# A two-layer attention and feed-forward kernel: the first feed-forward's token halves run half a block apart

## The edit

The two halves of the feed-forward are put half a block apart on all engines: `up`, `turn` (transposes) and `add_down` are issued for one half while the other is elsewhere in the block. The banks that hold the sum for `h` are opened once by `rows_transposed`, as products with the identity, and stay open over the three blocks, so that the product of the identity with `h` in each block is gone; the down biases are added up beforehand. The up bias is put in its bank by a bf16 product of three bf16 parts of the bias with a selecting matrix, over 96 rows.

The fp4 weights get tiles of their own and are quantized on VectorE inside attention 0, one step in each of the sequences 0 to 5, between the two maxima of the next sequence; GpSimd (POOL) scales them there. The context rows are transposed inside the last sequence of attention 0, and the value products are placed one pair of sequences at a time between the last transposes and projection; their bias sums stand between the steps of the last rows on VectorE. The rows of half 0 are transposed before the last rows are normalized. The VectorE loop over sequences is unrolled.

```diff
-        w4 = big1[:, 10528:10528 + NWG]
-        w4q = big2[:, 7632:7632 + NWG]
+        w4 = sb("w4", [P, NWG])
+        w4q = sb("w4q", [P, NWG])
...
-        q_tmp = [big1[:, 7168 + NWG * i:7168 + NWG * (i + 1)] for i in range(3)]
+        q_tmp = [sb(f"q_tmp{i}", [P, NWG]) for i in range(3)]
...
-            pool.wait_ge(A.input_ready, count(B - 1))
-            pool.wait_ge(y_powed, count(3))
-            nc.gpsimd.memset(w4[FF - 2 * P:P, 0:6 * D].rearrange("p (k c i) -> p k c i", k=2, c=3)[:, :, 2, :], 0.0)\
-                .then_inc(w4_zero, 1)
-            pool.wait_ge(w4_zero, 1)
-            with pool.Fori(5, B) as t:
-                pow_x(t - 2)
-                pow_y(t - 1)
-            pool.wait_ge(A.mixed, count(B - 1, 1, 2))
+            pow_x(3)
+            pow_y(4)
+            pow_x(4)
+            pow_y(5)
+            pool.wait_ge(w4_levels, 1)
+            levels_scaled(nc.gpsimd, w4q, NWG, sc4[0]).then_inc(w4q_rdy, 1)
+            pool.wait_ge(A.mixed, count(3, 1, 2))
...
-            pool.wait_ge(w4_levels, 1)
-            levels_scaled(nc.gpsimd, w4q, NWG, sc4[0]).then_inc(w4q_rdy, 1)
...
-            attend0(B - 1, 1, True, False)
+            exponentials0(B - 1, 0, maskcol[:, B - 1:B])
+            exponentials0(B - 1, 1, 0.0)
+            outT0(B - 2)
+            act.wait_ge(ctxT_ps, 1)
+            for g in range(2):
+                last = nc.scalar.activation(ctxT[:, g * 512:(g + 1) * 512], banks[2 + g], ACT.Copy)
+            last.then_inc(ctxT_rdy, 1)
+            save_y(B - 2)
             outT0(B - 1)
             save_y(B - 1)
...
             for blk in range(3):
                 for g in range(2):
                     n = 2 * blk + g + 1
                     act.wait_ge(upT_ps, n)
                     nc.scalar.activation(gT[g], banks[4 + g], ACT.Gelu, bias=vcol[:, R_BETA + blk:R_BETA + blk + 1],
                                          scale=vcol[:, R_GAMMA + blk:R_GAMMA + blk + 1]).then_inc(gelu, 1)
-                for g in range(2):
-                    act.wait_ge(down_ps, 2 * blk + g + 1)
+                    act.wait_ge(down_ps, n)
                     nc.scalar.activation(hT[:, g * 512:(g + 1) * 512], banks[6 + g], ACT.Identity,
                                          bias=vcol[:, R_BIAS + 2 * blk + 1:R_BIAS + 2 * blk + 2]).then_inc(h_ready, 1)
                 upper(blk)
...
+            def w4_step(t):
+
+                if t == 0:
+                    dve.wait_ge(ld["fp4"], 16 * 5)
+                    amax(w4, NWG)
+                elif t == 1:
+                    inverse_scales(NWG, sc4[0])
+                elif t == 2:
+                    ratios(w4, NWG)
+                elif t == 3:
+                    steps(NWG)
+                elif t == 4:
+                    link(nc.vector.tensor_tensor(q_tmp[2][:, :], q_tmp[0][:, :], q_tmp[1][:, :], ALU.add))
+                elif t == 5:
+                    nc.vector.tensor_tensor(q_tmp[2][:, :], q_tmp[2][:, :], q_tmp[1][:, :], ALU.subtract)\
+                        .then_inc(w4_levels, 1)
...
                     x_rows_normed(t - 2, par)
+                w4_step(t)
                 maximum0(t + 1, 1 - par, 1)
...
+            def bias_operands():
+
+                part = lambda v, k: v[32 * k:32 * k + NLIN, :]
+                link(nc.vector.tensor_copy(part(bias_parts, 0), vec_rows[0:NLIN, :]))
+                link(nc.vector.tensor_tensor(part(bias_rest, 1), vec_rows[0:NLIN, :], part(bias_parts, 0), ALU.subtract))
+                link(nc.vector.tensor_copy(part(bias_parts, 1), part(bias_rest, 1)))
+                link(nc.vector.tensor_tensor(part(bias_rest, 2), part(bias_rest, 1), part(bias_parts, 1), ALU.subtract))
+                nc.vector.tensor_copy(part(bias_parts, 2), part(bias_rest, 2))
+                link(nc.vector.tensor_reduce(
+                    bias_row[:, :], ident.rearrange("p (r c two) -> p c r two", r=4, two=2)[:, 0:3, :, 0], axis=AX.X,
+                    op=ALU.add))
+                nc.vector.tensor_tensor(vcol[:, R_BIAS + 3:R_BIAS + 4], vcol[:, R_BIAS + 1:R_BIAS + 2],
+                                        vcol[:, R_BIAS + 3:R_BIAS + 4], ALU.add)
+                link(nc.vector.tensor_copy(bias_hot[:, :, :], bias_row[:, :].unsqueeze(2).broadcast_to([P, 3, P])))
+                link(nc.vector.tensor_tensor(vcol[:, R_BIAS + 5:R_BIAS + 6], vcol[:, R_BIAS + 3:R_BIAS + 4],
+                                             vcol[:, R_BIAS + 5:R_BIAS + 6], ALU.add))
...
-            dve.wait_ge(ld["bc"], 64)
-            attend0_vecs(1, 1, 1)
-            with dve.Fori(1, B // 2 - 1) as i:
-                attend0_vecs(2 * i, 0, 2)
-                attend0_vecs(2 * i + 1, 1, 2)
-            attend0_vecs(B - 2, 0, 2)
+            dve.wait_ge(ld["bc"], 16)
+            bias_operands()
+            for t in range(1, B - 1):
+                attend0_vecs(t, t % 2, min(t, 2))
...
             t, par = B - 1, (B - 1) % 2
             rows_after(t - 2, par)
-            dve.wait_ge(ld["fp4"], 16 * 5)
-
-            def last_outputs():
-                x_rows_normed(t - 2, par)
-                rows_before(t - 1, 1 - par)
-                divide(A, t, 0, DH0)
-                divide(A, t, 1, DH0)
-
-            quantize_levels(w4, NWG, sc4[0], last_outputs).then_inc(w4_levels, 1)
+            x_rows_normed(t - 2, par)
+            rows_before(t - 1, 1 - par)
             rows_after(t - 1, 1 - par)
+            divide(A, t, 0, DH0)
+            divide(A, t, 1, DH0)
             x_rows_normed(t - 1, 1 - par)
-            rows_before(t, par)
-            rows_after(t, par)
-            x_rows_normed(t, par)
-
-            dve.wait_ge(v1_ones, 1)
-            for k in range(4):
+
+            def add_v1_bias(k):
                 dve.wait_ge(v1_ps, k + 1)
                 last = nc.vector.tensor_tensor(
                     v1[:, 2 * k:2 * k + 2, :, 0:H * V1].rearrange("p b c (h n) -> p (b c) h n", n=V1)[:, :, :, 0:DH1],
-                    banks[4 + k].rearrange("p (c h d) -> p c h d", c=4, d=DH1),
+                    banks[V1_BANK[k]].rearrange("p (c h d) -> p c h d", c=4, d=DH1),
                     bc[:, BC_BVA:BC_BVA + 2, :].rearrange("p c (h d) -> p c h d", d=DH1).unsqueeze(1)
                     .broadcast_to([P, 2, 2, H, DH1]), ALU.add)
                 last.then_inc(v1_rdy, 1)
 
-
+            dve.wait_ge(v1_ones, 1)
+            add_v1_bias(0)
+            add_v1_bias(1)
+            rows_before(t, par)
+            add_v1_bias(2)
+            rows_after(t, par)
+            add_v1_bias(3)
+            x_rows_normed(t, par)
...
             for blk in range(3):
                 for g in range(2):
                     n = 2 * blk + g + 1
+                    rows = banks[2 + g].rearrange("p (t d) -> p t d", d=D)
                     dve.wait_ge(up_ps, n)
-                    moments(banks[2 + g].rearrange("p (t d) -> p t d", d=D), 4 * g, 4)
-                for g in range(2):
-                    n = 2 * blk + g + 1
-                    rows = banks[2 + g].rearrange("p (t d) -> p t d", d=D)
+                    moments(rows, 4 * g, 4)
+                    if g == 0:
+                        rotation_straight(blk)
+                    else:
+                        rotation_turned(blk)
                     if n > 2:
                         dve.wait_ge(upT_ps, n - 2)
                     normalized(2 + n, yn[g].rearrange("p (t d) -> p t d", d=D), rows, 4 * g, 4).then_inc(up_norm, 1)
-                rotation(blk)
 
             for g in range(2):
+                rows = banks[2 + g].rearrange("p (t d) -> p t d", d=D)
                 dve.wait_ge(hrows_ps, g + 1)
-                moments(banks[2 + g].rearrange("p (t d) -> p t d", d=D), 4 * g, 4)
-            for g in range(2):
-                normalized(9 + g, rows_n[:, 4 * g:4 * g + 4, :],
-                           banks[2 + g].rearrange("p (t d) -> p t d", d=D), 4 * g, 4)\
-                    .then_inc(rows_ready, 1)
+                moments(rows, 4 * g, 4)
+                normalized(9 + g, rows_n[:, 4 * g:4 * g + 4, :], rows, 4 * g, 4).then_inc(rows_ready, 1)
...
+            def context_transposes():
+                pe.wait_ge(A.expd, count(B - 1, 0, 2))
+                for t in range(B):
+                    last = nc.tensor.transpose(banks[2 + t // 4][:, (t % 4) * P:(t % 4 + 1) * P], c_rows[:, t, :], ident)
+                last.then_inc(ctxT_ps, 1)
...
                     scores_for_max(t + 1, 1 - par, 0)
+                else:
+                    context_transposes()
                 mix0(t, 0)
...
+            def value_products(k):
+                for t in (2 * k, 2 * k + 1):
+                    last = mm(banks[V1_BANK[k]][:, (t % 2) * 256:(t % 2 + 1) * 256], ctxT[:, t * P:(t + 1) * P],
+                              w1T[:, VA:VT + 1, :], start=True, stop=True)
+                last.then_inc(v1_ps, 1)
+
+            pe.wait_ge(ctxT_rdy, 1)
+            pe.wait_ge(A.expd, count(B - 1, 1, 2))
+            value_products(0)
```

(227 more changed lines are left out.)

30 lines of the change are left out of this document (14 added, 16 removed).

## The computation

```python
x = x + _L0_xattn_ref(ctx_1024, _layernorm(x), mask, ...)   # attention 0: 8 heads of 64, 256 keys
x = x + _L0_ffn_ref(_layernorm(x), qweights, scales, biases, lora_a, lora_b, ln_gamma, ln_beta)
x = x + _L1_xattn_ref(_layernorm(x), ctx_1024, ctx_1024, ...)   # attention 1: rotary, 8 heads of 16
x = x + _L1_ffn_ref(_layernorm(x), w_gate, w_up, w_down)        # fp4-quantized weights and rows

# _L0_ffn_ref: three blocks, each
#   h = h + linear_down(gelu(layernorm(linear_up(h)) * gamma + beta))
# with 128x128 matrices, dequantized, LoRA added, and a bias on each linear

def fp4_quant_dequant(x):            # blocks of 16 along the last axis
    scale = max(max(abs(xb)) / 6.0, 1e-12)
    xn = xb / scale
    idx = searchsorted(_MID, abs(xn))
    return _GRID[idx] * sign(xn) * scale
```

## Where the time went without the edit

| of the kernel before | value |
|---|---|
| median of the timed runs | 344.26 us |
| the profiled execution: its time / its span | 343.22 us / 341.4 us |
| busy, PE / DVE / ACT / POOL | 280.9 (82%) / 247.4 (72%) / 124.8 (37%) / 107.9 us (32%) |
| chain that ended last | PE 63%, DVE 23%, issue 6%, ACT 4% |
| 100 to 120 us (attention 0): PE / DVE busy | 19.96 / 15.67 us of 20 |
| 160 to 180 us (its end): PE / DVE busy, granted clock | 17.11 / 15.61 us of 20, 0.83 |

### Profiler output for the unedited kernel

One profiled execution on the slowest core, in us unless ns is written; L12 is line 12 of the kernel. 1 busy time (PEld: TensorE's weight loads), 2 busy tenths in 40 slices (PEclk: granted clock), 3 DMA queues, 4 the chain that ended last, 5 costly groups with the idle time before them and its releaser, 6 DMA issues.

```text
span 341.4 us, 5734 instructions
## 1 busy us (share of the span) xinstructions
PE 280.9 (82%) x1898; PEld 199.1 (58%) x1898; DVE 247.4 (72%) x629; ACT 124.8 (37%) x223; POOL 107.9 (32%) x85
## 2 busy tenths in 40 slices
PE   0489799857999999999699998849889898655865
PEld 0334344525788788888575455329677777324544
DVE  0689999254567778669867887873567798599893
ACT  0248677203413553343223234642333222411221
POOL 4307999943203414101332222251011111122110
PEclk9999999757999999999789999985999999888885
DMA  8900000000000000100000000000000000000001
GB/s 204 305 4 1 0 0 2 0 0 2 0 2 1 2 2 16 49 2 1 3 0 0 2 1 1 0 0 2 2 0 3 2 2 0 0 1 0 17 15 31
DMA packets 9682, 5.76 MB, mean 17 GB/s; under 512 B 2198, under 2 KB 9146, under 8 KB 9658
## 3 DMA queue, kind: packets, MB, share of 16 engines
q1 hardware_dynamic: 8576, 4.30, 4.8%
q10 hardware_dynamic: 1081, 1.14, 1.0%
HBM read 4.92 MB, written 0.52 MB: 16 GB/s over the span
## 4 chain that ended last, share of the span: by engine, by line
PE 63%; DVE 23%; issue 6%; ACT 4%; DMA 1%; POOL 1%; DVEq 1%; ACTq 1%
PE outs L1419 8%; PE outs L1648 6%; PE ring L1369 4%; PE scores L1404 3%; PE scores L1333 2%; PE scores L1341 2%; PE scores L1344 2%; PE outs L1346 2%; PE outs L1433 2%; PE scores L1335 2%; PE scores L1706 2%; PE ring L1382 2%; DVE wkv_s L844 2%; PE scores L1531 2%; DVE big L913 2%
## 5 line engine op out<-in xcount | busy, mean ns | idle before, releaser
L1648 PE MATMUL outs<-big,pe_room 128*128 128x96 f32 x256 | 35.7, 295 | 2.9 <-ACT pe_room L666 2.1
L360 POOL TENSOR_TENSOR rn<-ssq,mhalf 128x24 f32 (+1 forms) x8 | 33.2, 4170 | 11.2 <-DVE ssq L817 11.2
L1648 PEld LDWEIGHTS outs<-big,pe_room 128*128 128x128 f32 x256 | 33.1, 206 | 5.0 <-ACT pe_room L666 2.7
L1419 PE MATMUL outs<-big,pe_room 128*128 128x96 f32 x256 | 32.9, 280 | 0.6 <-ACT pe_room L555 0.6
L1419 PEld LDWEIGHTS outs<-big,pe_room 128*128 128x128 f32 x256 | 30.4, 192 | 3.9 <-ACT pe_room L555 2.0
L666 ACT ACTIVATE pe_room<-scores 128x1024 f32<-128x1024 f32 x16 | 16.3, 1027 | 41.0 <-PE scores L1630 41.0
L364 POOL TENSOR_TENSOR qkn<-big,rn 128x1536 f32<-128x1536 f32 x8 | 22.2, 2782 | 16.5 <-PE ring L1369 16.4
L854 DVE TENSOR_REDUCE negmax<-ring 128x4 bf16<-128x1024 f32 x16 | 19.6, 1222 | 10.0 <-PE ring L1386 10.0
L1102 DVE TENSOR_REDUCE negmax<-ring 128x4 bf16<-128x1024 f32 x16 | 19.6, 1224 | 9.5 <-PE ring L1607 9.2
L844 DVE CAST wkv_s<-big 128x512 bf16<-128x512 f32 x16 | 11.5, 719 | 16.7 <-ACT big L543 14.8
L441 POOL TENSOR_TENSOR rstd<-vpe,mhalf 128x1 f32<-128x1 f32 x8 | 4.8, 598 | 57.5 <-DVE vpe L1127 57.5
(11 more groups left out here) (256 smaller groups left out, 639.3 us busy)
## 6 DMA issues: line engine op xcount, KB each, us to landing
c_rows<-in_ctx SPq DMA_DIRECT2D x1, 512.0 KB, 4.9
x_rows<-in_x SPq DMA_DIRECT2D x1, 512.0 KB, 6.2
qkn<-in_w SPq DMA_DIRECT2D x1, 512.0 KB, 9.4
wkv_s<-in_wkv SPq DMA_DIRECT2D x1, 512.0 KB, 7.4
out_rows<-x_rows SPq DMA_DIRECT2D x8, 64.0 KB, 1.6
cst<-in_consts ACTq DMA_DIRECT2D x1, 454.0 KB, 6.8
bc<-in_vecs ACTq DMA_DIRECT2D x1, 384.0 KB, 6.7
qkn<-in_qweights SPq DMA_DIRECT2D x1, 384.0 KB, 7.7
```

Of the source, the lines that this page charges most:

```text
L360: nc.gpsimd.tensor_tensor(rn[:, t, :], ssq[:, t, :], mhalf[:, :], ALU.pow).then_inc(normed, 1)
L1419: last = mm(O[h // 4][:, (h % 4) * VN:(h % 4 + 1) * VN], probs[half][:, e * PAIRS + pair, :], v0[:, t, half, h * V0:h * V0 + VN], start=(h ...
L1648: last = mm(O[r // 2][:, (h % 4) * VN:(h % 4 + 1) * VN], probs[r // 2][:, (r % 2) * 4 + 2 * m + e, :], v1[:, t, m, h * V1:h * V1 + VN], st ...
```

## On the chip

New time over old: 1.0066, so slower.

The changed kernel takes 346.35 us (median of 20 runs, 342.38 to 349.79), the kernel before 344.32 us on the same chips (20 runs). The ratio is 1.0066, with a 95% interval of 1.0036 to 1.0096: the change made the kernel slower by 0.7%. The profiled execution took 343.81 us, with a span of 342.0 us.

A forecast was written before the change was run, and what follows sets the result against it. TensorE was taken to bound the first feed-forward. Blocks 4.5 us, less 1.5 us for the last half, plus 6 us at attention 0's end gave 9 us; less 4.4 us, net 4.6 us: 339.5 us, range 334.5 to 343.5 us.

The forecast's parts named there:

- TensorE bounds the feed-forward, three blocks give 4.5 us: First feed-forward: TensorE work falls to about 6.9 us, a block from 9.90 to 8.4 us; 3 x 1.5 = 4.5 us gained.
- a bias product shrunk in their place: Feed-forward blocks: two bias products of 0.86 us become bf16 ones, to an estimated quarter, saving 1.3 us per block.
- The end of attention 0: Transposes and value products move into waits, six quantizing operations leave VectorE, half 0 starts earlier: 6 us gained.
- The last half finishes alone, some 1.5 us: End of the first feed-forward: the last half finishes alone, giving back some 1.5 us.
- The price in attention 0: Quantizing steps ahead of the second maximum delay TensorE in three of six sequences, 3.9 us; bias operands perhaps 0.5 us.
- The clock: New TensorE waits in feed-forward and attention 0 lower its clock; block work 6.9 to 13.8 us, about 351 us; slower: 0.06.

## Review

### Why the prediction was wrong

The forecast was 339.5 us, faster by about 4.6 us; the kernel became 0.7% slower.

**The main cause.** The forecast counted 3.0 us from the blocks of the feed-forward: 4.5 us from three shorter blocks, less 1.5 us for the last half finishing alone. They brought 0.07 us. From the end of the first up products of both halves to the sums of both halves the kernel before took 29.69 us and the changed one 29.62 us. So of the gain only the earlier start is left, 5.87 us, and 0.12 us behind the sums. Against it stand 4.60 us in attention 0 (4.4 had been forecast), 0.43 us by which it starts later, and 1.63 us in the stages behind, at a lower granted clock, for which the forecast had no term. That adds up to the 0.6 us by which the profiled span grew.

Two timed experiments show which parts of the change cost. With the fp4 quantizing steps taken out of sequences 2 to 4 of attention 0 (into the time before the first sequence and into sequences 0 and 1), the kernel took 339.79 us, 1.5% less than the changed one. In its profile the three sequences were 4.29 us shorter, and attention 0 began 1.75 us earlier. With the halves in step and all else kept, it took 341.34 us, 1.1% less than the changed one. With both, and the bias operands moved, it took 335.77 us, a ratio of 0.979 to the kernel before; the single effects add up to 0.980.

**"TensorE bounds the feed-forward, three blocks give 4.5 us": the bound right, the sum mis-sized.** The prediction put the new block at 8.4 us where it had been 9.90. It measured 8.74 from block 1 to block 2. But from the first moments of half 0 to its last sum the changed kernel took 26.46 us (175.44 to 201.90) and the kernel before 28.49 (177.90 to 206.39), so 2.0 us were gained and not 4.5. The 9.90 us had not been the time of all three: from its first moments to the up products of block 1 the first block took 8.77 us before (177.90 to 186.67) and 8.88 after (175.44 to 184.32). In the last block two fp32 identity products of 0.86 us, which put the residual rows into the sum, stay as they were; the prediction counted a bias product shrunk in their place.

**The end of attention 0: the size right, in part by luck.** An estimated 6 us; by the first up products of both halves it was 5.87 us. The first moments of half 0 came at 175.44 and not 177.90 us, behind an attention 0 that ended 5.03 us later, which is 7.5 us. But about 2.0 us of this is clock, which the sum did not count. In the kernel before the granted clock was 0.50 from 166 to 172 us, and the 16 value products took 5.46 us on the chain; in the changed kernel it was 1.00 there, and they took 3.49 us.

**"The last half finishes alone, some 1.5 us": the other term that was mis-sized.** The sums of the two halves end 4.47 us apart (207.53 and 203.06), half a block, where they followed each other closely. Everything behind needs both. When both were done the changed kernel was ahead by 208.44 - (207.53 - 5.03) = 5.9 us, of 7.5 + 2.0 = 9.5 us gained up to the sum of half 0: the end took back 3.6 us. Halves in step have blocks of 9.23 and 9.84 us, where the staggered ones have 8.74 and 8.84, and still finish the stretch 1.84 us earlier: from the first up products of both halves to both sums they took 27.82 us. Of the 1.16 us that the middle block gained, 0.67 came without the stagger and 0.49 with it. The prediction did not ask what each was worth alone.

**The price in attention 0: the mechanism right, the sum a little low.** Three sequences with a step ahead of the second maximum were to cost 3.9 us and the bias operands 0.5. Against the kernel before they cost 3.62 and 0.87 us. But without the steps these sequences take 31.85 us, against 32.52 before the change, so that the steps cost 4.29 us; that the rest is the unrolled VectorE loop was not tested. Moving them also brought attention 0 forward by 1.75 us, as the cast of the keys then did not run beside a GpSimd operation.

**The clock: rightly feared, mostly in the wrong place.** The prediction's way to a slower kernel was a half clock at the new waits in the feed-forward and in attention 0. Its 351 us do not follow from its terms: three blocks of 13.8 instead of 8.4 us would add 16.2 us to 339.7, about 356 us. The profile of the changed kernel has 1.00 there. The loss stands behind it: from attention 1 on the same 695 products took 115.90 us and not 114.27, at 0.81 and not 0.84. It goes with what TensorE did in the feed-forward, as far as one profile of each kernel shows: with the halves in step these stages took 114.56 us, and with the stagger kept but its waits filled by products that nobody reads, also 114.56 us. The four profiles with the stagger and no fills have 115.90 to 116.39 us, the four others 114.27 to 114.56. The forecast sum had no term for it.

The Trainium skill, "TensorE: Matmul & The Clock Gate", section "What's actually happening", says that a monitor sets the clock by TensorE's recent activity and does not restart with the kernel. The traces agree in that identical later stages ran at 0.81 or at 0.83 to 0.84, according to what TensorE had done ahead of them; whether the monitor restarts with the kernel no run here shows.

**What stays open.** The first profile of the changed kernel is only 0.6 us of span above the kernel before, the timed difference is about 2 us. A second profile of the unaltered changed kernel had one more stretch at half clock in its first sequence of attention 0, from 84 to 91 us, which cost 2.7 us, and its mean clock of 0.899 is the one that recurs most often among the timed executions. Why it comes there is not shown. The kernel with the halves in step runs the same attention 0, and all its executions stood at 0.912 to 0.922. I first held that the missing time was a half-clock stretch in the feed-forward; neither profile of the changed kernel has one, though those of two altered kernels do. Filling the waits seems to gain some 2 us in the timed runs (345.56 beside 348.15 us), and its profile shows 1.34 us less behind the feed-forward but 1.74 us more in it; where the timed gain comes from is open. So is why waits in one stage should lower the clock of stages up to 100 us later.

### What to carry to other kernels

A stagger of two halves earns only the waits that it hides, and pays half a block at the first point where both halves are needed; with three blocks it must hide more than a sixth of a block in each. Here, against the halves in step, it hid 0.4, 0.5 and 1.0 us in the three blocks and paid some 3.6 us at the end. Measure it apart from the work that is removed in the same change. And when work is taken from the bounding engine, count from the start of the stage to the point where all its results are there, block by block: one middle block told of 1.2 us, and the stage gained 0.07. Work moved into an engine's idle time is free only where no instruction that the bounding engine waits for stands behind it; look at which sequences have that slack, as 1.3 us ahead of one maximum cost 1.1 to 1.3 us each time. When the bounding engine is unloaded, compare its granted clock in the later, unchanged stages too.

### What the runs showed of the hardware

An operation on one element per partition with two inputs in SBUF took 2.72 us on VectorE beside a GpSimd product of 2.76 us, and 0.16 us without one. A cast of 512 columns took 2.05 us beside a GpSimd sum, and 0.43 us ahead of it. The Trainium skill, "SBUF — State Buffer", section "SBUF: two separate sides", says that VectorE and GpSimd share a port pair that one of them holds for a whole instruction. The traces agree: the addition began at 91.97 us, 0.05 us behind the GpSimd product, and both ended at 94.7 us. That the operation was small did not help.

A stretch of TensorE at half clock can outlast the waits. In the changed kernel TensorE was busy without a gap from 229.69 us on, and the granted clock stayed at 0.50 until about 238 us.

The wait of 2.25 us behind the bias operands (TensorE idle at about 94 to 96 us) was followed by a half-clock stretch in two of the five profiles that have it (the spans of 14.4 us from sequence 1 to 2), and by none in three (12.78 us). The same instructions cost 1.6 us more or not, by nothing that the kernel sets there. Why is not shown.
